# Written-out head loops, one mask load and two reorderings in a two-layer graph-network kernel

**Trace summary.** One profiled execution on the slowest core, in us unless ns is written; L12 is line 12 of the kernel. 1 busy time (PEld: TensorE's weight loads), 2 busy tenths in 40 slices (PEclk: granted clock), 3 DMA queues, 4 the chain that ended last, 5 costly groups with the idle time before them and its releaser, 6 DMA issues.

```text
span 1755.5 us, 25140 instructions
## 1 busy us (share of the span) xinstructions
PE 1715.8 (98%) x8766; PEld 903.9 (51%) x8766; DVE 1397.4 (80%) x2457; ACT 876.1 (50%) x1288; POOL 2.4 (0%) x12
## 2 busy tenths in 40 slices
PE   8999999889999999999999999999999999999999
PEld 3444444444454444545454544545454544579659
DVE  8989769878888888888878888888888877678821
ACT  5989665726353444535353544445354453457220
POOL 0000000000000000000000000000000000000000
PEclk9999999999999999999999999999999999999999
DMA  7544751332232514232233414233241314400001
GB/s 264 151 145 128 272 203 57 118 93 73 84 100 75 140 23 134 55 104 72 85 101 110 138 27 131 54 103 72 84 130 44 102 46 132 147 8 32 19 27 64
DMA packets 135625, 173.27 MB, mean 99 GB/s; under 512 B 21912, under 2 KB 98248, under 8 KB 133200
## 3 DMA queue, kind: packets, MB, share of 16 engines
q1 hardware_dynamic: 133376, 165.43, 31.5%
q10 hardware_dynamic: 2128, 6.29, 0.9%
HBM read 164.78 MB, written 6.91 MB: 98 GB/s over the span
## 4 chain that ended last, share of the span: by engine, by line
PE 79%; DVE 9%; ACT 5%; DMA 4%; issue 2%; SPq 0%; DVEq 0%; ACTq 0%
PE ps L1974 25%; PE ps L2007 17%; PE ps L1994 17%; PE ps L1863 9%; PE ps L2151 4%; PE ps L2159 3%; DMA w_raw<-in_L_gnn_W_dram 2%; PE ps L1919 2%; DMA xt<-in_x_dram 1%; DMA mask_half<-mask_dram 1%; DVE w_low L932 1%; ACT h_high L1603 1%; PE ps L2095 1%; PE ps L1843 1%; DVE h_low L953 1%
## 5 line engine op out<-in xcount | busy, mean ns | idle before, releaser
L1974 PE MATMUL ps<-p_high,xh 128*128 128x512 f16 x720 | 273.8, 380 | 1.8 <-DVE work L924 1.8
L1974 PE MATMUL ps<-p_low,xh 128*128 128x512 f16 x720 | 273.5, 380 | 0.0
L1974 PE MATMUL ps<-p_high,xl 128*128 128x512 f16 x720 | 273.4, 380 | 0.0
L1863 PE MATMUL ps<-dst_hot,src_hot 128*128 128x512 f16 x1024 | 224.0, 381 | 9.9 <-DVE dst_hot L760 9.0
L1994 PE MATMUL ps<-z_high,w_high 128*128 128x512 f16 x576 | 218.3, 379 | 6.0 <-DVE w_low L932 4.5
L1994 PE MATMUL ps<-z_high,w_low 128*128 128x512 f16 x576 | 218.3, 379 | 0.0
L1994 PE MATMUL ps<-z_low,w_high 128*128 128x512 f16 x576 | 218.3, 379 | 0.0
L1573 ACT ACTIVATE z_high<-work 128x512 f16<-128x512 f32 x96 | 60.5, 630 | 232.9 <-DVE work L924 232.9
L1863 PEld LDWEIGHTS ps<-dst_hot,src_hot 128*128 128x128 f16 x1024 | 99.9, 98 | 133.6 <-DVE src_hot L758 10.8
L1560 ACT ACTIVATE p_high<-tb 128x512 f16<-128x512 f32 x126 | 79.4, 630 | 146.7 <-DVE tb L888 146.7
L2007 PE MATMUL ps<-w_high,h_high 128*128 128x512 f16 x760 | 139.0, 326 | 3.6 <-DVE w_low L937 3.5
(11 more groups left out here) (266 smaller groups left out, 2890.1 us busy)
## 6 DMA issues: line engine op xcount, KB each, us to landing
w_raw<-in_L_gnn_W_dram SPq DMA_DIRECT2D x192, 384.0 KB, 3.9
wv<-in_L_gnn_W_dram SPq DMA_DIRECT2D x48, 384.0 KB, 3.9
mask_half<-mask_dram SPq DMA_DIRECT2D x14, 1024.0 KB, 8.9
work<-in_L_gnn_W_dram SPq DMA_DIRECT2D x12, 768.0 KB, 6.8
wv<-in_L_gnn_W_dram SPq DMA_DIRECT2D x12, 768.0 KB, 6.2
as_row<-logit_rows SPq DMA_DIRECT2D x16, 512.0 KB, 6.7
ab_rows<-ab_dram SPq DMA_DIRECT2D x15, 512.0 KB, 4.7
arow<-in_L_gnn_a_src_dram SPq DMA_DIRECT2D x8, 384.0 KB, 5.2
```

Source lines behind the costliest of these rows:

```text
L1863: mm = pe.matmul(ps[:, b, :], src_hot[:, c % RING, b * P:(b + 1) * P], dst_hot[:, c % RING, :], start=(j == 0), stop=(j == CG - 1))
L1974: mm = pe.matmul(bank[(k + 1) % 2], a[:, s, kk], b[j][:, s, :], start=(s == 0 and n == 0), stop=(s == NT - 1 and n == 2))
```

**Timings so far.**

| what | value |
|---|---|
| time, median of 3 (lowest to highest) | 1754.31 us (1753.67 to 1754.48) |
| the profiled execution: its time, its span | 1757.55 us, 1755.5 us |
| TensorE busy | 1715.8 us, 98% |
| VectorE busy | 1397.4 us, 80% |
| ScalarE busy | 876.1 us, 50% |
| share of the chain that ended last: PE, DVE, ACT, DMA, issue | 79%, 9%, 5%, 4%, 2% |
| moved by DMA | 173.27 MB |
| of it by the two instruction queues | 1.13 and 0.43 MB |

**Task.**

```python
def gat_layer(x, W, a_s, a_d, b, edge_index, concat):
    h = (x @ W).reshape(n, H, C)
    alpha_s = jnp.einsum('nhc,hc->nh', h, a_s)
    alpha_d = jnp.einsum('nhc,hc->nh', h, a_d)
    e = jax.nn.leaky_relu(alpha_s[src] + alpha_d[dst], 0.2)
    m = jax.ops.segment_max(e, dst, num_segments=n)
    e = jnp.exp(e - m[dst])
    denom = jax.ops.segment_sum(e, dst, num_segments=n)
    alpha = e / (denom[dst] + 1e-16)
    out = jax.ops.segment_sum(h[src] * alpha[:, :, None], dst, num_segments=n)
    return out.reshape(n, H * C) + b

h = relu(layernorm(x))
h = elu(gat_layer(h, W1, a_src1, a_dst1, b1, edges))        # 8 heads of 768
x = x + gat_layer(h, W2, a_src2, a_dst2, b2, edges)         # 1 head of 768
h = relu(layernorm(x))
x = x + gcn(h, W, b, edges)        # self loops added, both sides scaled by 1 / sqrt(degree)
```

**Change tried.** The hardware loop over pairs of heads becomes a Python loop on SP, VectorE, ScalarE and TensorE, so that all pairs are written out and `u` is a number at build time. The mask is loaded once, for the first head of the second half (`v == H`), and not for each of the heads 2 to 15; for the first half it stays where ScalarE wrote it. In head 0 the first part of W2 is split at step 6 and no longer at step 7. In the tail `x1_made(4)` moves ahead of `x1_stats` of tiles 2 and 3.

```diff
         def load_stats(sp, v):
-            hv, fv = (reg(sp, n) for n in (v % H, (v // H) % 2))
             sp.wait_ge(m_top, v * DT + S)
             sp.sem_inc(m_sp, 1)
-            sp.dma_start(as_row[:], logit_rows[bass.ds(hv, 1), :].to_broadcast([P, N])).then_inc(m_as, 16)
-            sp.dma_start(mask[:], mask_dram[bass.ds(fv, 1), :, :, :]).then_inc(m_mask, 16)
+            sp.dma_start(as_row[:], logit_rows[v % H:v % H + 1, :].to_broadcast([P, N])).then_inc(m_as, 16)
+            if v == H:
+                sp.dma_start(mask[:], mask_dram[1:2, :, :, :]).then_inc(m_mask, 16)
...
-        FIRST = ({6: 2, 8: 3, 9: 4, 10: 5}, {7: 0, 8: 1, 9: 2, 10: 3, 11: 4, 12: 5},
+        FIRST = ({6: 2, 8: 3, 9: 4, 10: 5}, {6: 0, 8: 1, 9: 2, 10: 3, 11: 4, 12: 5},
                  {5: 0, 6: 1, 7: 2, 8: 3, 9: 4, 10: 5, 11: 6, 12: 7}, 13, 14, None, None)
...
             dve.wait_ge(m_as, v * 16 + (16 + S))
-            dve.wait_ge(m_mask, v * 16 + (16 + S))
+            if v >= H:
+                dve.wait_ge(m_mask, 16 + S)
...
             for t in range(4):
-                x1_stats(dve, t)
+                if t < 2:
+                    x1_stats(dve, t)
                 counts_low(dve, 2 * t)
                 counts_low(dve, 2 * t + 1)
+            x1_made(dve, 4)
+            for t in (2, 3):
+                x1_stats(dve, t)
             variance(dve, 0, 4)
-            for t in (4, 5):
-                x1_made(dve, t)
+            x1_made(dve, 5)
             inverse_root(dve, 0, 4, 1, 1)
...
-                with dve.Fori(half * H + (2 if half == 0 else 0), half * H + (H if half == 0 else H - 2), 2) as u0:
+                for u0 in range(half * H + (2 if half == 0 else 0), half * H + (H if half == 0 else H - 2), 2):
                     dve_pair(dve, u0)
...
-                with pe.Fori(half * H + 2, half * H + (H if half == 0 else H - 2), 2) as u0:
+                for u0 in range(half * H + 2, half * H + (H if half == 0 else H - 2), 2):
                     pe_pair(pe, u0, half)
```

More of the change, by code:

```diff
@@ L528, in sync_tail @@
             sp.wait_ge(m_as, 16 * 2 * H + S)
-            sp.wait_ge(m_mask, 16 * 2 * H + S)
+            sp.wait_ge(m_mask, 16 + S)
             sp.wait_ge(m_abr[0], 16 * H + S)
@@ L617, in _ @@
             sp.dma_start(b1r, env["b1"].rearrange("(c p) -> c p", p=P)).then_inc(s_b1, 16)
-            for s in (*m_w1, *m_w2, m_store, m_as):
+            for s in (*m_w1, *m_w2, m_store, m_as, m_mask):
                 sp.sem_inc(s, S)
@@ L622, in _ @@
                 sp.sem_inc(s, 16 + S)
-            for s in (m_mask, m_abs):
-                sp.sem_inc(s, 32 + S)
+            sp.sem_inc(m_abs, 32 + S)
             for n in range(2):
@@ L648, in _ @@
                     sp_pair(sp, 0)
-                with sp.Fori(half * H + (2 if half == 0 else 0), half * H + (H if half == 0 else H - 2), 2) as u0:
+                for u0 in range(half * H + (2 if half == 0 else 0), half * H + (H if half == 0 else H - 2), 2):
                     sp_pair(sp, u0)
@@ L1079, in dve_pair @@
                             dve.wait_ge(m_as, 2 * 16 + 16 + S)
-                            dve.wait_ge(m_mask, 2 * 16 + 16 + S)
                             dve.wait_ge(m_ab, 2 + S)
@@ L1087, in dve_pair @@
                             dve.wait_ge(m_as, 3 * 16 + 16 + S)
-                            dve.wait_ge(m_mask, 3 * 16 + 16 + S)
                             dve.wait_ge(m_ab, 3 + S)
@@ L1810, in _ @@
                     act_pair(act, 0)
-                with act.Fori(half * H + (2 if half == 0 else 0), half * H + (H if half == 0 else H - 2), 2) as u0:
+                for u0 in range(half * H + (2 if half == 0 else 0), half * H + (H if half == 0 else H - 2), 2):
                     act_pair(act, u0)
```

**Predicted.** TensorE, busy for 98% of the span, sets the time, so only its own waits can be won back. Credits 2.0 + 1.8 + 1.0 + 1.0 + 2.2 = 8.0 us gave 1746.3 us, range 1740.5 to 1751.5.

**Effect.** Run time stayed within half a per cent, down by 0.35%.

| | before | after |
|---|---|---|
| median of 9 runs | 1754.3 us (1753.57 to 1754.56) | 1748.04 us (1746.74 to 1749.93) |
| ratio, 95% interval | | 0.9965 [0.9957, 0.9973] |
| the profiled execution: its time, its span | 1757.55, 1755.5 us | 1748.07, 1746.3 us |

The change made the kernel faster by 0.35% (0.27% to 0.43%), which is 6.1 us (4.7 to 7.5); the two medians lie 6.3 us apart. The two profiled executions lie 9.2 us apart in their spans, since the one of before took 3.2 us more than the median of its kernel; so the terms read from this one pair of traces come out larger than the timed gain.

The account below looks back on a forecast made before the run.

Parts of the forecast that it names:

- Loops: At turns of TensorE's loop, two stops before the denominator's product vanish once the loop is written out; 2.0 us off.
- register arithmetic on the other engines: Register arithmetic leaving VectorE, ScalarE and the queue lies beside a busy TensorE and is worth nothing by itself.
- the strongest rival: Written-out streams make TensorE wait for instructions, 1.2 us in each of 14 heads: 17 us added, about 1763 us; slower at 0.04.
- Tail: Degree sums' 2.6 us wait for the fifth result shrinks as statistics of tiles 2 and 3 come behind it; 2.2 us off.
- Mask: In head 1 VectorE waits 7.0 us for the mask; TensorE's later 1.8 us wait for scaled z goes; 1.8 us off.
- Fewer bytes for the W1 tiles: Fewer bytes bring W1 tiles sooner where the second half starts; 1.0 credited of 4.5 us of waits for W1's low part.
- W2's first part: The first wait for W2's low part held TensorE up to 1.6 us; of 3.5 us of such waits, 1.0 credited.
- The warning of the prediction: At W2's low part VectorE is close to full, so what is gained may come back as a later wait.

**Why the prediction held: two parts carried it, two credits failed.**

The prediction was 1746.3 us, as a sum of five credits of 8.0 us; the measured median is 1748.04 us, 6.3 us below the 1754.3 us of before, and inside the range of 1740.5 to 1751.5 us.

**The main cause.** TensorE was without a gap at a head's pace, so only its own waits could pay. Two of them made most of the gain, and all of it as far as the times resolve: the stops at the turns of its loop, and the wait of the degree sums for the fifth attention result. With these two parts alone, the mask still loaded for each head, the kernel took 0.9959 [0.9946, 0.9971] of the time before, 7.2 us less, against 0.9965 [0.9957, 0.9973] for the whole change.

**Loops, credited with 2.0 us: right in kind, somewhat small.** The credit was the idle time named issue. In the chain the products around a turn count longer as well: between heads 3 and 4 it cost 1.7 us, of which 1.18 us were named issue. From head 2 to head 7 the z products start 394.09 us apart before, 391.33 us with TensorE's loop alone written out, and 391.32 us with the whole change: 2.8 us. With all loops written out and nothing else it was 392.64 us, as two late W1 loads fell into that stretch; timed, this kernel gave 2.6 us (1.2 to 4.2). That register arithmetic on the other engines is worth nothing by itself was borne out between these heads, where TensorE's own loop gave all of it, but not at the start of the second half: there a wait of TensorE for W1's low part was 1.3 us with TensorE's loop alone written out, as before, and 0.9 us with all of them.

**That instructions might not come in time was the strongest rival, and it did not happen.** No head of the written-out kernel has a wait named issue before its denominator, and the instruction queues moved 1.52 MB against 1.56 MB. The Trainium skill, in "Runtime: NRT & Kernel Launch", section "Instruction fetch mechanics", says that a long kernel need not fit in the instruction memory, as the sequencer fetches the next block while it runs the current one, and that this prefetch is purely sequential. By that rule, the trace agrees: straight code ran without a stop, and the two stops stood where the stream jumps back, though the third such place, between heads 11 and 12, had none. The Trainium skill, in "Advanced Engine Details and Errata", section "Control Flow Timing", gives about 51 ns for a plain branch and 108 ns for a compare-and-branch. By these figures the branch alone is not the price of a turn, which measured 1.1 and 1.7 us in the trace of before. What fills the rest was not measured.

**Tail, credited with 2.2 us: right, and the wait fell by 2.4.** The degree sums waited 2.6 us before and 0.2 us after, once the fifth result no longer stood behind two tiles' statistics; the statistics that moved behind them cost nothing, as the convolution took 62.17 us in every trace. From the tail's row products to the convolution it took 87.17 us before and 83.70 us after. The stretch has a second part that was not credited. These are the window of the degree sums and the eighth attention tile before (its bounds, its length, busy times, and after POOL the granted clock, the DMA share and GB/s):

```profile
1625.80:1640.12 14.32, 14.29 (x177) 14.12 (x178) 11.83 (x31) 3.48 (x5) 0.00 (x0) 0.76 0.01 2
```

and after:

```profile
1617.45:1630.87 13.42, 13.42 (x177) 13.21 (x178) 12.26 (x35) 3.69 (x6) 0.00 (x0) 0.87 0.01 1
```

The same products took 14.3 us at a mean granted clock of 0.76 behind the long wait and 13.4 us at 0.87 behind the short one. This is not certain in every execution: of the five traces with the long wait four were granted 0.75 or 0.76, but the fifth, with only W2's part moved, 0.87, and its stretch took 13.2 us. Timed alone the reordering gave 1.8 us (0.2 to 3.2).

**Mask, credited with 1.8 us: the wait is gone, and only the traces show a worth.** TensorE waited 1.7 to 3.6 us in head 1 for a scaled z in every trace of a kernel that loads the mask for each head, and not at all in the two that load it once. VectorE's 7.0 us became 1.7 us, since the row of logits still has to land. From the last products that count the edges to the z products of head 2 the traces took 245.38 us with the whole change and 243.25 us with the mask part alone, against 246.90 to 248.84 us in the six that load the mask for each head; of the 2.1 us between the first two, 1.7 us are the clock's, which stayed at its higher level in head 1 of that one execution. Timed alone the part made no difference that could be told from none (0.9994 [0.9985, 1.0003]); its execution lost 1.9 us again where two W1 loads landed late.

**Fewer bytes for the W1 tiles, credited with 1.0 us: wrong in cause.** At the start of the second half TensorE's wait for W1's low part went from 1.3 to 0.9 us, and it is 0.9 us too with the loops written out and the mask still loaded for each head, but 1.5 us with the mask loaded once and TensorE's loop kept. The 0.4 us came with the loops of the other engines. Nor did the mask make W1 tiles late. In every trace the late ones are the same twelve, one in each of the heads 2 to 13: the load that is issued next behind a store of 4 KB to `ab_dram`; at most one other load in a trace took over 10 us. With the mask's loads taken out these twelve took 10.5 to 12.3 us, and 10.2 to 11.7 us before. What holds them up stays open, as the store was never moved.

**W2's first part, credited with 1.0 us: wrong.** The wait of 1.6 us vanished under its own name and came back under two others. ScalarE makes W2's high part first; a step sooner, its 0.92 us stand ahead of the terms and the bias that VectorE and TensorE wait for, so the bias came 0.4 us later and the next wait, for W1's low part, grew from 1.3 to 3.1 us. All of TensorE's waits in head 0 were 8.4 us before and 9.0 us with this part alone. The warning of the prediction, that the gain may come back as a later wait, should have been the forecast.

**The sum.** Without the two credits that failed it is 6.0 us, near the 6.3 us measured, but this is partly chance: the mask's 1.8 us in it are not resolved by any time, the terms that were right measured larger in the traces, and the two profiled executions differ by 9.2 us. The execution profiled before took 3.2 us more than its median, so a single trace does not fix a term of a microsecond.

**What to carry to other kernels.**

When an engine is busy for 98% of the span, list its own waits and ask of each whether the change removes it or moves it: a part made sooner on a helper engine that is nearly full delays whatever stood behind it there. Read a loop's turn as the difference of period between heads with and without a turn, not as the idle time alone. Small terms from one pair of traces need a second execution, or other kernels that share the stretch, before they are believed.

**What the runs showed of the hardware.**

A turn of TensorE's hardware loop behind heads 3 and 5 cost 1.1 to 1.8 us in the four traces of kernels that keep it, 1.7 and 1.1 us in that of before. Not every turn did: in the trace of before the one between heads 11 and 12 left the head at 78.26 us, like a head without a turn. What sets this apart was not tried.

Loads of 384 KB had a median of 3.6 to 4.2 us from issue to landing, but in each of eight traces twelve of them took 9.1 to 12.5 us, with or without the mask's loads: in every head from 2 to 13 the one issued 3.5 to 3.7 us behind a store of 4 KB. Three traces show the store's own landing, 9.1 to 12.9 us after its issue, and there the load landed 1.5 to 4.3 us later still. In heads 2 to 6 and 9 to 13, where such a load took 11.6 us or more, the head was 0.2 to 1.2 us longer than the usual 78.26 us. In the trace of the whole change none of the twelve took more than 10.5 us, and none of these heads was longer; why the loads were quicker there is open.
